# Seven block products for the eight components' weights, the tokens taken in two halves

**Trace summary.** The page is one execution under the profiler, slowest core; times in us unless marked ns, Lnnn a source line. Parts: engine busy times, 40 slices in busy tenths (PEclk is TensorE's granted clock), DMA queues, the critical chain, the costliest instruction groups (busy, mean ns, idle before and its releaser), DMA issues.

```text
span 2454.2 us, 28957 instructions; the slowest of 8 cores (2406.6 to 2454.2 us)
## 1 busy us (share of the span) xinstructions
PE 2389.2 (97%) x10256; PEld 1968.1 (80%) x10256; DVE 993.0 (40%) x1236; ACT 653.5 (27%) x896; POOL 634.9 (26%) x266
## 2 busy tenths in 40 slices
PE   4999999999999999999999999999999999989997
PEld 3788888888888888888888888888888887867886
DVE  5550023343433433434343333434422222784576
ACT  5652311121112112111211211121112114752660
POOL 2421332222222222222222222222222212322331
PEclk9888999999999999999999999999999999998889
DMA  6743631211122122211212212221122114578457
GB/s 192 200 116 103 136 76 40 68 56 52 52 52 69 44 61 61 58 55 43 69 52 61 56 48 57 56 69 43 49 51 66 52 56 105 145 168 270 121 154 206
DMA packets 86110, 213.84 MB, mean 87 GB/s; under 512 B 9552, under 2 KB 9680, under 8 KB 85968
## 3 DMA queue, kind: packets, MB, share of 16 engines
q1 hardware_dynamic: 67536, 178.42, 27.7%
q10 hardware_dynamic: 18432, 33.56, 4.8%
HBM read 170.01 MB, written 41.94 MB: 86 GB/s over the span
## 4 chain that ended last, share of the span: by engine, by line
PE 90%; DVE 3%; DMA 2%; SPq 1%; issue 1%; ACT 1%; POOL 1%; ACTq 0%; DVEq 0%; POOLq 0%
PE pg L509 45%; PE pg L511 45%; DMA w<-wall 1%; SPq L360 1%; DVE sm L967 1%; POOL b L833 1%; DMA ggD<-sm 0%; DMA sm<-pcD 0%; DVE pg L976 0%; DVE sm L958 0%; DVE pg L955 0%; DMA xaD<-sm 0%; DMA sm<-xT 0%; SPq L420 0%; ACT b L580 0%
## 5 line engine op out<-in xcount | busy, mean ns | idle before, releaser
L509 PE MATMUL pg<-q,b 128*128 128x512 f32 x5120 | 2027.0, 396 | 36.0 <-DVE q L982 16.4
L511 PE MATMUL pg<-q,b 128*128 128x512 f32 x5120 | 2023.7, 395 | 0.0
L509 PEld LDWEIGHTS pg<-q,b 128*128 128x128 f32 x5120 | 982.6, 192 | 248.5 <-issue 45.4
L511 PEld LDWEIGHTS pg<-q,b 128*128 128x128 f32 x5120 | 983.0, 192 | 204.6 <-issue 1.0
L833 POOL TENSOR_TENSOR b<-w,b 128x1024 fp32r<-128x1024 f32 x204 | 497.2, 2441 | 1786.6 <-ACT b L580 1786.4
L580 ACT ACTIVATE b<-w 128x1024 fp32r<-128x1024 f32 x204 | 215.6, 1057 | 800.0 <-PE pg L511 747.5
L935 DVE COPY_PREDICATED sm<-msk,pg 128x512 f32<-128x512 uint8 x224 | 164.5, 737 | 577.1 <-ACT pg L693 577.1
L693 ACT ACTIVATE pg<-pg,vecsb 128x512 f32<-128x512 f32 x224 | 148.3, 662 | 632.3 <-PE pg L511 632.3
L919 DVE SCALAR_TENSOR_TENSOR msk<-pg,selbd,sm 128x512 uint8<-128x512 f32 x192 | 143.5, 750 | 361.4 <-PE pg L511 361.4
L824 POOL TENSOR_TENSOR w<-w,w 128x1024 f32<-128x1024 f32 x56 | 139.5, 2490 | 5.7 <-DMA w<-wall 5.7
L913 DVE TENSOR_SCALAR msk<-pg,selbd 128x512 uint8<-128x512 f32 x32 | 24.0, 751 | 279.8 <-PE pg L511 279.8
(11 more groups left out here) (59 smaller groups left out, 530.6 us busy)
## 6 DMA issues: line engine op xcount, KB each, us to landing
w<-wall SPq DMA_DIRECT2D x212, 512.0 KB, 4.6
sm<-xT SPq DMA_DIRECT2D x52, 256.0 KB, 10.1
sm<-pcD SPq DMA_DIRECT2D x46, 256.0 KB, 6.7
xaD<-sm ACTq DMA_DIRECT2D x32, 256.0 KB, 3.9
ggD<-sm ACTq DMA_DIRECT2D x32, 256.0 KB, 4.8
pcD<-sm SPq DMA_DIRECT2D x32, 256.0 KB, 5.4
gD<-sm ACTq DMA_DIRECT2D x32, 256.0 KB, 3.5
sm<-ggD SPq DMA_DIRECT2D x32, 256.0 KB, 6.8
```

The costliest lines, as they stand in the source:

```text
L509: tensor.matmul(bank[:, :], b1[r][:, k * P:(k + 1) * P], cols(x1, k), start=(k == 0), stop=False)
L511: return tensor.matmul(bank[:, :], b2[r][:, k * P:(k + 1) * P], cols(x2, k), start=False, stop=(k == KC - 1))
```

**Starting point.**

| | before |
|---|---|
| time, median of 3 runs (lowest to highest) | 2438.73 us (2433.86 to 2455.55) |
| the profiled execution | 2455.76 us, span 2454.2 us on the slowest core, 2406.6 us on the fastest |
| TensorE busy | 2389.2 us (97%), 10256 matmuls |
| VectorE busy | 993.0 us (40%) |
| ScalarE busy | 653.5 us (27%) |
| GpSimd busy | 634.9 us (26%) |
| the chain that ended last | TensorE 90%, VectorE 3%, DMA 2% |
| DMA | 213.84 MB, mean 87 GB/s |

**Computes.**

```python
xn = layernorm(x)                                   # x: [8, 2048, 1024]
gate, xa = split(xn @ w_in.T)                       # w_in: [2048, 1024]
xc = causal_conv4(xa, w_conv) + b_conv              # depthwise, 4 taps
forget, inp = split(xc @ w_gates.T + b_gates)       # w_gates: [2048, 1024]
alpha = exp(-8 * softplus(forget_base) * sigmoid(forget))
u = sqrt(1 - alpha**2 + 1e-6) * sigmoid(inp) * xc
h = scan(h[t] = alpha[t] * h[t-1] + u[t])           # along the tokens
s = (gelu(gate) * h) @ w_out.T                      # w_out: [1024, 1024]
logits = xn @ sel_w.T + sel_b                       # 8192 rows: 8 per output
comp   = xn @ comp_w[n].T + comp_b[n]               # n = 0..7, 1024 rows each
f = comp[argmax over n of logits]                   # per token and output
out = x + s * silu(f)
```

**Change tried.** The tokens are taken in two halves of 1024, and every stage from the projections to the output runs once per half. For a component, two row blocks and the two halves of the 1024 input channels make a 2 x 2 block matrix of weights, and two tiles with the two halves of the channels a 2 x 2 matrix of activations. Seven products (P1 to P7) with sums of blocks take the place of eight; each product has four channel blocks, so eight matmuls. GpSimd makes the four sums of weight blocks (`sums`), VectorE and ScalarE the four sums of activations and their two parts once per half (`forms`, `t1`, `forms2`), and VectorE adds the products up to the results (`result`). Weights are loaded and split once per half. The convolution adds up in two PSUM banks, from inputs that stay in SBUF.

```diff
-for _i in range(8):
-    UNITS.append(("cmp", _i, 0, (0, 1, 2, 3), 16 + 16 * _i))
-    for _n in range(1, 8):
-        UNITS.append(("sel", _i, _n, (0, 1, 2, 3), 16 + 16 * _i + 2 * _n))
-        UNITS.append(("cmp", _i, _n, (0, 1, 2, 3), 16 + 16 * _i + 2 * _n + 1))
...
 for _h in range(2):
-    U_W2[_h] = len(UNITS)
+    V0[_h] = len(ITEMS)
+    ITEMS += [("gate", _h, _m, 0, (0,)) for _m in range(8)]
+    ITEMS += [("gate", _h, _m, 0, (1,)) for _m in range(8)]
+    ITEMS += [("xa", _h, _m, 0, (0, 1)) for _m in range(8)]
+    for _p in range(4):
+        for _n in range(8):
+            if _n > 0:
+                for _e in range(2):
+                    SEL[(4 * _h + _p, _n, _e)] = len(ITEMS)
+                    ITEMS.append(("sel", _h, 2 * _p + _e, _n, (0, 1)))
+            CMP[32 * _h + 8 * _p + _n] = len(ITEMS)
+            ITEMS.append(("cmp", _h, _p, _n, (0, 1)))
...
+PROD = (("P1", 0, 2, 0), ("P2", 1, 3, 0), ("P6", 3, 4, 1), ("P7", 4, 5, 2),
+        ("P5", 2, 6, 1), ("P4", 5, 7, 2), ("P3", 6, 4, 3))
+
+RES = (("C11", "P2", 3, 0), ("U2", "P6", 4, 0), ("U3", "P7", 5, 0), ("U4", "P5", 6, 0),
+       ("C22", "P5", 6, 1), ("C21", "P4", 7, 1), ("C12", "P3", 4, 0))
...
+        def UU(i):
+
+            return slot((4, 14)[i])
...
+            def strassen(c):
+                u = CMP[c]
+                h, n = ITEMS[u][1], c % 8
+                for j, (name, form, bank, step) in enumerate(PROD):
+                    tensor.wait_ge(p_b2, STEP0[u] + step + 1)
+                    g = GBEG[u] + j
+                    if name == "P3":
+                        tensor.wait_ge(v_c, 7 * c + 2)
+                    elif c % 32 == 0 and bank >= 6:
+                        tensor.wait_ge(v_cv, 64 * (h + 1))
+                    else:
+                        bank_free(g)
...
+            def sums(c, lo, hi):
+
+                a11, a12, a21, a22, s1, s2 = [cols(wc, i) for i in range(6)]
+                for i in range(lo, hi):
+                    if i == 0:
+                        gpsimd.wait_ge(d_wc, 32 * (c + 1))
+                        if c % 32:
+                            gpsimd.wait_ge(v_c, 7 * c - 1)
+                        gpsimd.tensor_tensor(s1, a21, a22, OP.add).then_inc(p_s, 1)
+                    if i == 1:
+                        gpsimd.wait_ge(p_s, 4 * c + 1)
+                        gpsimd.tensor_tensor(s2, s1, a11, OP.subtract).then_inc(p_s, 1)
+                    if i == 2:
+                        gpsimd.tensor_tensor(a21, a11, a21, OP.subtract).then_inc(p_s, 1)
+                    if i == 3:
+                        gpsimd.wait_ge(p_s, 4 * c + 2)
+                        gpsimd.wait_ge(p_b2, STEP0[CMP[c]] + 1)
+                        gpsimd.tensor_tensor(a12, a12, s2, OP.subtract).then_inc(p_s, 1)
...
+            for u in range(NI):
+                kind, _, m, n, _ = ITEMS[u]
+                if kind == "cmp":
+                    c = 32 * ITEMS[u][1] + 8 * m + n
+                    for step in range(4):
+                        split_b2(u, step)
+                        if step == 0:
+                            sums(c, 0, 4)
+                    continue
+                if kind == "sel" and m % 2 == 0:
+                    diff(u)
                     diff(u + 1)
-                gpsimd.wait_ge(a_b1, u + 1)
...
+                split_b2(u)
...
+            def result(c, i):
+
+                u = CMP[c]
+                _, h, p, n, _ = ITEMS[u]
+                name, prod, bank, add = RES[i]
+                vector.wait_ge(mm, GBEG[u] + [x[0] for x in PROD].index(prod) + 1)
+                vector.wait_ge(*((a_p, c + 1) if i < 2 else (v_c, 7 * c + (2, 2, 3, 3, 4)[i - 2])))
+                src = pg[bank][:, :]
+                if name[0] == "U":
+                    vector.tensor_tensor(UU(name == "U3"), src, UU(add), OP.add).then_inc(v_c, 1)
+                    return
...
+                out = src
+                if n == 0:
+                    out = ACC(j)
+                    if p > 0:
+                        vector.wait_ge(d_gs[j], 16 * (c // 8))
...
+                vector.scalar_tensor_tensor(out, src, vecs[:, b:b + 1], UU(add), OP.add,
+                                            OP.add).then_inc(v_c, 1)
+                if n == 0:
+                    return
+                vector.wait_ge(v_c, 7 * c + i + 1)
+                vector.wait_ge(v_mk, 4 * (7 * (c // 8) + n - 1) + j + 1)
+                vector.wait_ge(*left(c - 1, j))
+                vector.copy_predicated(ACC(j), MSK(j), src).then_inc(v_acc, 1)
...
+            for h in range(2):
+                ln_sums(2 * h + 1)
+                ln_var(2 * h + 1)
+                ln_scale(2 * h + 1)
```

More of the change, by code:

```diff
@@ L18 @@
 TT = 512
-NT = 4
 EPS = 1e-5
@@ L38 @@
 VW = 194
[L40 to L43, removed]
+NR = 4
 PRE = 4
 PRE3 = 3
[L49 to L56, removed]
@@ L71 @@
[L71 to L89, removed]
@@ new lines, with ring @@
+GEND = GBEG[1:] + [len(GROUPS)]
+PREV, _last = [], {}
+for _g, _bk in enumerate(BANK):
+    PREV.append(_last.get(_bk))
+    _last[_bk] = _g
+def ring(u):
+    kind, h = ITEMS[u][:2]
+    if kind == "sel":
+        return ITEMS[u][2] % 2
+    if u < W20[h]:
+        return (u - V0[h]) % NR
+    return (u - W20[h]) % NR
+STEP0 = []
+B_FREE = []
+W_FREE = []
+W_BUF = []
+W_USE = []
+_n, _bl, _wl, _wu = 0, {}, {}, {}
+for _u, _it in enumerate(ITEMS):
+    STEP0.append(_n)
+    if _it[0] == "cmp":
+        _steps = ((4, 5), (6, 7), (8, 9), (10,))
+        _wb = "pair"
+    else:
+        _steps = ((2 * ring(_u), 2 * ring(_u) + 1),)
+        _wb = ring(_u) + (4 if _u < V0[_it[1]] + 24 and ring(_u) >= 2 else 0)
+    for _hs in _steps:
+        B_FREE.append(max(_bl.get(_x, 0) for _x in _hs))
+        for _x in _hs:
+            _bl[_x] = GEND[_u]
+    if _it[0] == "cmp":
+        _bl[4], _bl[5] = GBEG[_u] + 2, GBEG[_u] + 2
+        _bl[6], _bl[7] = GBEG[_u] + 5, GBEG[_u] + 5
+        _bl[8], _bl[9] = GBEG[_u] + 6, GBEG[_u] + 6
+    W_FREE.append(_wl.get(_wb, 0))
+    W_BUF.append(_wb)
+    _n += len(_steps)
+    _wl[_wb] = _n
+    _wu[_wb] = _wu.get(_wb, 0) + 1
+    W_USE.append(_wu[_wb])
@@ L105, in build, with use, before @@
+BUF_G = [(_q % 4 if _q < 16 else _q % 8) for _q in range(32)]
+BUF_X = [(_q % 6 if _q < 16 else (_q - 16) % 10) for _q in range(32)]
+def use(buf, q):
+    return buf[:q + 1].count(buf[q])
+def before(buf, q):
+    last = [p for p in range(q) if buf[p] == buf[q]]
+    return last[-1] if last else None
+POS = (0, 3, 2, 1)
 def build():
@@ L123, in sem @@
             return es.enter_context(nc.semaphore(n))
[L125 to L132, removed]
+        wp = [sb(f"wp{i}", [P, D]) for i in range(4)]
+        wc = sb("wc", [P, 3 * D])
+        bs1 = [sb(f"bs1_{i}", [P, D], F32R) for i in range(2)]
+        bs2 = [sb(f"bs2_{i}", [P, D], F32R) for i in range(2)]
+        bc1 = sb("bc1", [P, 4 * TT], F32R)
+        bc2 = sb("bc2", [P, 4 * TT], F32R)
+        with nc.sbuf_tensor("wk", [P, 6 * TT], F32) as wk:
+            pass
+        bx = sb("bx", [P, 6 * TT], F32R)
+        q1 = [sb(f"q1_{i}", [P, 8 * TT], F32R) for i in range(2)]
+        q2 = [sb(f"q2_{i}", [P, 8 * TT], F32R) for i in range(2)]
+        qt1 = sb("qt1", [P, 16 * TT], F32R)
+        qt2 = sb("qt2", [P, 16 * TT], F32R)
+        sm = sb("sm", [P, 9 * TT])
+        msk = sb("msk", [P, 4 * TT], U8)
         vecs = sb("vecsb", [P, VW])
@@ new lines, in slot, with piece_buf, pair_buf @@
+            if s < 16:
+                return cols(wc, s - 10)
+            if s < 22:
+                return cols(wk, s - 16)
+            return cols(wp[2 + (s - 22) // 2], s % 2)
+        def piece_buf(u):
+            w = W_BUF[u]
+            return wp[w][:, :] if w < 4 else wk[:, (w - 6) * 3 * TT:(w - 6) * 3 * TT + D]
+        def pair_buf(step):
+            if step < 2:
+                return bc1[:, step * D:(step + 1) * D], bc2[:, step * D:(step + 1) * D]
+            lo, hi = (0, D) if step == 2 else (D, D + TT)
+            return bx[:, lo:hi], bx[:, 3 * TT + lo:3 * TT + hi]
@@ L296, in _, with left @@
+                return v_mk, 4 * (7 * blk(u) + n - 1) + j + 1
+            r = 16 * h + 2 * m + t + 1
+            return (a_fg if kind == "f" else a_ig if kind == "i" else v_o2), r
+        def left(c, j):
+            b, n = divmod(c, 8)
+            if n > 0:
+                return v_acc, picked(b, n, j)
+            return v_c, 7 * c + (1, 7, 6, 5)[j]
         @block.sync
         def _(sync):
-            def load_w(u):
-                if u >= NU:
-                    return
[L301 to L309, removed]
-                    else:
[L311 to L314, removed]
@@ L363, in load_gg, with piece_row, piece @@
-            def load_gg(r):
+            def piece_row(u):
+                kind, h, m, n, _ = ITEMS[u]
+                if kind == "sel":
+                    return 16 + 16 * m + 2 * n
+                return m + {"xa": 0, "gate": 8, "f": 144 + m, "i": 145 + m, "out": 160}[kind]
+            def piece(row):
```

(224 more changed lines are left out.)

999 lines of the change are left out of this document (489 added, 510 removed).

**Outcome.** The kernel now needs 4.8% more time.

The changed kernel took 2570.57 us (median of 4 runs, 2552.3 to 2659.3) beside 2447.14 us before: ratio 1.0484, 95% interval 1.0377 to 1.0591. Part of the difference did not come again: measured again later, beside the experiments, the unchanged change took 2494.4 us against 2421.6 us, 1.0294 (1.0264 to 1.0325). Both say slower; the forecast was faster.

A forecast was written before the change was run, and what follows sets the result against it. TensorE, busy 97% of the span, was taken to bound the kernel: 2439 - 116 (fewer matmuls) + 42 (late component 0) + 40 (second half begins) + 10 (start) = 2415 us, range 2345 to 2490.

The forecast's parts named there:

- the edges: Component 0's sums wait for C21, so sums, split and differences come some 7 us late, six times inside the halves: 42 us.
- The saving: Seven products per component and row block instead of eight: 512 fewer matmuls at 0.2266 us, 116 us less on TensorE's path.
- the sum of the waits: Added waiting: 42 us at component 0, 40 us between the halves, 10 us on the start.
- Beginning anew: Between the halves, two tiles of layer norm and the convolution output's conversion put 40 us on the path; start 10 us more.
- the norm: Two tiles of layer norm between the halves, each 14 sums and 24 later operations on VectorE, 26 us; part of 40 us.
- The rival that was named: GpSimd operations stretch by a quarter, steps take 29 us not 27: 100 us more, 2515 us; slower by over 1%, chance 0.25.
- The lower clock: Stalls followed by a lower granted clock, as in the 0.81 stretch, also push towards slower; no size given.
- The 0.81 that the prediction read: Granted clock in the stretch after the first half's end, cited as an example of stalls followed by a lower clock.

**Why the prediction was wrong.**

The forecast was 2415 us, faster: 116 us saved in matmuls against 92 us of new waits. Of these it put 42 us on the edges, where component 7 of one pair of row blocks is followed by component 0 of the next, 40 us on the place where the second half of the tokens begins, and 10 us on the start.

- **The saving was right.** 9744 matmuls ran where 10256 had, and where nothing waits they come every 0.226 us (664 in 150 us, GpSimd 85% busy), as they did before. 512 x 0.2266 = 116 us are truly gone.
- **The main cause of the slower time is TensorE standing still, and running at a lower clock after each standstill, at places that the kernel before does not have: some 197 us.** With the change run again, where no stretch of 0.81 followed the edges, TensorE was idle 198.7 us of 2493.6; the kernel before, on a core with a mean clock of 0.994, 64.6 us of 2413.0. That is 134 us. The matmuls that ran took 2294.9 us, where 9744 x 0.2266 = 2208; before, 2348.4 where 10256 x 0.2266 = 2324: another 63 us, put down to the clock. 134 + 63 - 116 = 81 us, the difference of the two spans; the timed ratio, 1.0294, makes it 71 us.
- **The step that failed is the sum of the waits: 92 us where some 196 came, and each of its three terms was about half of what it should have been.** The table estimates what a stretch lost, idle time and low clock together, as its length less 0.2266 us for each of its matmuls (the pace before, 2207 in 500 us without a gap). The seam is where the first half of the tokens ends and the second begins.

| us lost | before | change run again | edges closed | added by the change | forecast |
|---|---|---|---|---|---|
| start, 0 to 200 us | 47 | 68 | 70 | 21 | 10 |
| the lists of selections and components: 200 to 1100 and 1500 to 2300 us (before: 200 to 1500) | 0 | 88 | 24 | 88 | 42 |
| seam, 1100 to 1500 us, and end, from 2300 us (before: end, from 1500 us) | 41 | 128 | 127 | 87 | 40 |

- **The edges were seen, and priced too low.** The prediction had sums that wait for a result (C21), because they share a buffer with another (U3), and splits that come late for it. Closing the edges (U3 in a free buffer, silus earlier, the next differences ahead of the last split) brought the ratio from 1.0294 to 1.0044, 60 us: some 40 us of idle time and 23 us of low clock (2294.9 - 2271.8 busy). That TensorE was idle 47 us at the six edges, near the 42 forecast, is in part luck: 23 us of it ended with the late split, and 24 us with VectorE's selections, behind the store of the finished block, which was not in the sum. And a standstill costs more than itself: with TensorE held 14 times for 5.6 us in the kernel before, each hold cost 8.1 us.
- **Beginning anew was priced too low by more: 50 us for the second half and the start, where some 109 us were added even with the edges closed.** That kernel is still 0.44% slower than before, 11 us, although 116 us of matmuls are gone. In the seam alone TensorE is idle 69 us (400 less 331.3, in the change run again) at a clock of 0.91; at the start it is idle 49 us of the first 200, against 34 us before.
- **And the reason given for that term, the norm, was largely wrong as far as its statistics go.** Leaving out the second half's mean and variance gave 14 us with the edges closed, and some 10 us, within the error, with them open. The wait of the first output groups for VectorE went, but TensorE then waited for weight splits, whose weights had not landed. Loads of the next tile and of weights, stores and the recurrence meet in the seam, and the norm is only one of them; its loads, centring and scaling were not left out. Which of them sets the seam was not tried and stays open. The order of the loads in the one queue is the next suspect, by the 54 us in which ScalarE waited there for weights.
- **The rival that was named, GpSimd stretched by a busier VectorE, did not come**: 2.42 us an operation against 2.44. The lower clock, named beside it without a price, did come.
- **The first measurement, 1.0484, has one thing more.** Its profile shows the granted clock at 0.81 for some 150 us after each of three edges in the first half (192 matmuls in 50 us against 222), 70 us more of busy time than in the later run (2364.5 - 2294.9), where the same edges were followed by 1.00. Holds of 5.6 us in the kernel before did not bring it about either, and with the second statistics left out two cores had it ahead of any edge. So it is not charged to the change; what brings it stays open, and so does whether the edges bring it where the first measurement was made. The 0.81 that the prediction read after the first half's end in the kernel before is no better a sign: core 0 of the same execution had 0.97 in the same 100 us.

**What to carry to other kernels.**

Price a standstill of TensorE by what it costs with the clock behind it, not by its length; and count the places where a schedule begins anew, since this kernel, 97% busy, had its overlap in the one long list (no gap on core 0 from 200 to 1500 us) that the change cuts in two. When a buffer is reused across two steps, look at the shortest step, not the mean: GpSimd's work fitted into the 27 us of a step with selections and came late behind the 12.7 us of one without. And before a stage is blamed, leave it out: the next wait may stand right behind it.

**What the runs showed of the hardware.**

- After holds of 5.6 us the granted clock was 0.55 to 0.60 in the 4 us stretches around the restart, so mostly the lower of the two levels (1.2 GHz), and 1.00 after that. The Trainium skill (TensorE: Matmul & The Clock Gate, "Part 1: The HAM clock gate") says that the clock falls to 1.2 GHz when TensorE idles and that activity releases it; the trace agrees.
- A mean clock of 0.81, between the two levels, held for some 150 us at a time, in either kernel and not in every run. The same part of the skill tells of a peak-current limiter at 13/16 of the clock, 0.8125, once three cores of a die run dense matmuls, held while the load lasts. The number agrees; the rest does not: in the kernel before all eight cores ran dense matmuls at 1.00 from 300 to 2000 us (7501 or 7502 in these 1700 us on each).
- VectorE and GpSimd hold each other up in some forms. In the changed kernel a subtraction of two SBUF operands took 2.70 us when it began beside a GpSimd operation, which itself took 2.79 us where 2.40 is usual, and the next such subtraction took 0.69 us:

```profile
110.30 2.70 DVE L1163 TENSOR_TENSOR wc<-wc,sm 128x512 f32<-128x512 f32 x1
113.10 0.69 DVE L1165 TENSOR_TENSOR sm<-sm,wc 128x512 f32<-128x512 f32 x1
```
```profile
109.66 2.79 POOL L1071 TENSOR_TENSOR bc<-wk,bc 128x1024 fp32r<-128x1024 f32 x1 [1.22 <-ACT bc L768]
```

The Trainium skill (SBUF — State Buffer, "SBUF: two separate sides") calls the port pair that the two share an exclusive lock for a whole instruction, also against a VectorE operation with two SBUF inputs; the trace agrees, as the subtraction ended 0.55 us after the GpSimd operation. The convolution shows the same and a way out. With the sum in SBUF, in the kernel before, its multiply-add took 752 ns at the median, but up to 2703 and 1359 in the mean: three in a row took 2.46 us at 414.4 us, with GpSimd idle, and 4.41 us at 501.4, beside a GpSimd operation. With the sum in PSUM, in the changed kernel, each took 746 to 759 ns, also from 174.4 to 192.5 us, where GpSimd worked almost without a pause.
